# Eight block products for the heads beside passes, a ring of five row steps, and a rearranged opening

## The edit

For heads 10 to 31 (`FEW` = 10) the ten block products become eight: sums of products that two result blocks share are accumulated in one PSUM bank, copied by ScalarE to the other bank (`share`), and completed there by products of differences, of kernel blocks (`tdiff`, formed once in DRAM at the start and loaded per head) and of row-pair blocks (`xdiff`, formed by GpSimd). These eight products stand at four places of the slot instead of two. The ring of `x` rows has five steps; rows of steps 5 to 7 are loaded after the store of the step five before. From step 2 on, `transpose_h`, `round_h` and `split_h` are done in the slot of the step's normalisation, ahead of its last `gate_up`. In the opening, 38 transposes whose result nobody reads stand around the first transposes of context, the first loads of `x` go from ScalarE's queue to SyncE's behind the first Toeplitz load, the first activation stands ahead of the data, and head 0 has its query transposes ahead of its last convolution block.

```diff
-    YW = DIAG * 2 * HD + DIAG
+    YW = DIAG * 2 * HD
-    ACC_STEPS = 6
+    ACC_STEPS = 5
+    FEW = LAG + 1
+    SHARED = 6
+    y_at = [sum(SHARED if h >= FEW else LB for h in range(g)) for g in range(H + 1)]
...
+        def closing(s):
+            return post_of(s) if s >= LAG else None
...
+            def load_x(n):
                 if n >= ACC_STEPS:
                     sp.wait_ge(stored, ROW_INC * BB * (n - ACC_STEPS + 1))
-                wait(sp, x_stats, n * BB)
...
+            def load_differences(g):
+                sp.wait_ge(y_ready, y_at[g])
+                sp.dma_start(tdiff[:, 0:2 * P], toeplitz(g, D1, 2 * P)).then_inc(tdiff_loaded, 16)
+                sp.dma_start(tdiff[:, 2 * P:3 * P], toeplitz(g, D2, P)).then_inc(tdiff_loaded, 16)
...
             load_toep(0)
+            for bb in range(BB):
+                for b in range(BLOCK_BATCHES):
+                    sp.dma_start(batch_of(acc_of(0, bb), b), batch_rows(x, 0, bb, b)).then_inc(x_loaded[bb], 16)
             load_toep(1)
+            sp.wait_ge(kdiff_ready, 3)
+            sp.dma_start(kpad[:, KROW:KALL], kp[:, KROW:KALL]).then_inc(kdiff_written, 16)
...
+            def differences(g):                                            # GpSimd
+                pool.wait_ge(y_ready, y_at[g])
+                pool.wait_ge(kv_ready, g + 1)
+                w = B * PAIRS
+                x = kv[g % 2]
+                nc.gpsimd.tensor_tensor(xdiff[:, 0:2 * w], x[:, 0:2 * w], x[:, w:3 * w], ALU.subtract)
+                nc.gpsimd.tensor_tensor(xdiff[:, 2 * w:3 * w], x[:, 0:w], x[:, 2 * w:3 * w],
+                                        ALU.subtract).then_inc(xdiff_ready, 1)
...
+            def share(g, first):                                           # ScalarE
+                act.wait_ge(y_ready, y_at[g] + (2 if first else 4))
+                act.wait_ge(y_evac, y_at[g] + (0 if first else 3))
+                a, b = (ps[:, Y_BANK + i, 0:B * PAIRS] for i in range(2))
+                nc.scalar.activation(*((b, a) if first else (a, b)), ACT.Copy).then_inc(y_evac, 1)
...
-            for bb in range(BB):
-                for b in range(BLOCK_BATCHES):
-                    act.dma_start(batch_of(acc_of(0, bb), b), batch_rows(x, 0, bb, b)).then_inc(x_loaded[bb], 16)
+            act.wait_ge(consts_ready, 1)
+            nc.scalar.activation(idle[:, :], minus_half[:, :], ACT.Copy)
...
+            def convolve_few(g, part):                                     # TensorE
...
+                if part == 0:
+                    pe.wait_ge(toep_loaded[g % 2], toep_count(g))
+                    pe.wait_ge(kv_ready, g + 1)
+                    pe.wait_ge(y_evac, y_at[g])
+                    product(0, t_of(0), x_of(0), True, True).then_inc(y_ready, 1)
+                elif part == 1:
+                    pe.wait_ge(y_evac, y_at[g] + 1)
+                    product(0, t_of(1), x_of(1), False, True).then_inc(y_ready, 1)
+                elif part == 2:
+                    pe.wait_ge(tdiff_loaded, 32 * (g - FEW + 1))
+                    pe.wait_ge(xdiff_ready, g - FEW + 1)
+                    pe.wait_ge(y_evac, y_at[g] + 2)
+                    product(0, t_less(1), x_less(0), False, True).then_inc(y_ready, 1)
+                    product(1, t_of(2), x_of(2), False, True).then_inc(y_ready, 1)
+                else:
+                    pe.wait_ge(y_evac, y_at[g] + 4)
+                    product(1, t_less(2), x_less(2), False, True).then_inc(y_ready, 1)
+                    product(0, t_less(0), x_less(1), False, False)
+                    product(0, t_of(0), x_of(3), False, False)
+                    product(0, t_of(3), x_of(0), False, True).then_inc(y_ready, 1)
...
+            warm(10)                           # idle transposes of ident into GATE_BANK
             transpose_c(0)
+            warm(28)
...
-                if g is not None:
-                    for j in range(LB if late else LB - 1):
+                if few(g):
+                    convolve_few(g, 0)
+                elif g is not None:
+                    for j in range(LB if late and not closing_row(s) and s > 0 else LB - 1):
                         convolve(g, j)
+                if s == 0:
+                    transpose_q(query_of(s))
+                    convolve(g, LB - 1)
...
                     gate_up(p, 0, 0)
+                if few(g):
+                    convolve_few(g, 1)
...
                     gate_up(p, 0, 1)
+                if few(g):
+                    convolve_few(g, 2)
                 down(last, 0)
...
                 down(last, 1)
...
-                if g is not None and not late:
+                if few(g):
+                    convolve_few(g, 3)
+                elif g is not None and not late:
                     convolve(g, LB - 1)
...
+                if closing(s) is not None:
+                    transpose_h(closing(s))
                 if p is not None:
                     gate_up(p, 1, 1)
```

More of the change, by code:

```diff
@@ L60, in xattn_ffn, with toeplitz @@
     blocks_to = [BB * sum(len(steps) for _, steps in PASSES[:p]) for p in range(len(PASSES) + 1)]
+    FEW = LAG + 1
+    SHARED = 6
+    y_at = [sum(SHARED if h >= FEW else LB for h in range(g)) for g in range(H + 1)]
     KROW = PAD + L + 1
-    kpad_dram = nc.dram_tensor("kpad", (H, KROW), F32)
+    D1, D2, D3 = KROW, KROW + 3 * P, KROW + 5 * P
+    KALL = KROW + 7 * P
+    kpad_dram = nc.dram_tensor("kpad", (H, KALL), F32)
     kpad = kpad_dram.ap()
-    toeplitz = bass.AP(tensor=kpad_dram, offset=0, ap=[[KROW, H], [1, P], [1, L]])
+    def toeplitz(g, at, count):
+        return bass.AP(tensor=kpad_dram, offset=g * KALL + at, ap=[[1, P], [1, count]])
     gu_dram = nc.dram_tensor("gu_parts", (GROUPS, 2, P, GU_W), F32R).ap()
@@ L86, in xattn_ffn @@
         kv = [sb(f"kv{i}", [P, JB * PAIRS]) for i in range(2)]
+        xdiff = sb("xdiff", [P, 3 * B * PAIRS])
         toep = [sb(f"toep{i}", [P, L]) for i in range(2)]
+        tdiff = sb("tdiff", [P, 3 * P])
         cT = sb("cT", [P, JB * STEP_HEADS * CW])
@@ L101, in xattn_ffn @@
         minus_half = sb("minus_half", [P, 4])
-        kp = prod[0:H, 0:KROW]
-        k_loaded = prod[0:H, KROW:KROW + L]
-        dcol = prod[0:H, KROW + L:KROW + L + 1]
+        idle = sb("idle", [P, 4])
+        kp = prod[0:H, 0:KALL]
+        k_loaded = a_full[0:H, 0, :]
+        dcol = a_full[0:H, 1, 0:1]
         ps = stack.enter_context(nc.psum_tensor("ps", [P, 8, 512], F32))
@@ L114, in xattn_ffn @@
         kp_ready = sem("kp_ready")
+        kdiff_ready = sem("kdiff_ready")
         kpad_written = sem("kpad_written")
+        kdiff_written = sem("kdiff_written")
         c_loaded = [sem(f"c_loaded{i}") for i in range(BB)]
@@ L118, in xattn_ffn @@
         toep_loaded = [sem(f"toep_loaded{i}") for i in range(2)]
+        tdiff_loaded = sem("tdiff_loaded")
         wnat_loaded = [sem(f"wnat_loaded{i}") for i in range(WNAT)]
@@ L139, in xattn_ffn @@
         kv_ready = sem("kv_ready")
+        xdiff_ready = sem("xdiff_ready")
         y_ready = sem("y_ready")
@@ L219, in hidden_of @@
             n = post_of(s - 2) if s - 2 < LAG - 1 else None
-            return n if n is not None else post_of(s - 1) if s - 1 >= LAG - 1 else None
+            return n if n is not None else post_of(s - 1) if s == LAG else None
+        def closing(s):
+            return post_of(s) if s >= LAG else None
         def context_of(s):
@@ L229, in averaged, with few, toep_count, closing_row @@
             n = s // STEP_HEADS + 1
-            return n if s % STEP_HEADS == 1 and n < STEPS else None
+            return n if n < STEPS and s % STEP_HEADS == (1 if n < ACC_STEPS else 2) else None
+        def few(g):
+            return g is not None and g >= FEW
+        def toep_count(g):
+            return sum(32 if few(h) else 16 for h in range(g % 2, g + 1, 2))
         def multiplied_in(s):
             return head_of(s) if s != LAG - 1 else None
+        def closing_row(s):
+            return s in (LAG - 1, LAG)
         def held_in(s):
@@ L269, in xattn_ffn @@
             t_order += [("w",) + gu for gu in prepared(s, 2)]
+            if closing(s) is not None:
+                t_order += [("h", closing(s), bb) for bb in range(BB)]
         t_at = {key: i for i, key in enumerate(t_order)}
@@ L305, in load_rows @@
                         sp.dma_start(batch_of(cnat[:, bb, :], b), batch_rows(ctx, n, bb, b)).then_inc(c_loaded[bb], 16)
+                if n < ACC_STEPS:
+                    load_x(n)
+            def load_x(n):
                 if n >= ACC_STEPS:
                     sp.wait_ge(stored, ROW_INC * BB * (n - ACC_STEPS + 1))
-                wait(sp, x_stats, n * BB)
                 for bb in range(BB):
+                    sp.wait_ge(x_loaded[bb], ROW_INC * n)
                     for b in range(BLOCK_BATCHES):
@@ L313, in load_toep @@
             def load_toep(g):
-                wait(sp, y_ready, (g - 1) * LB)
-                src = toeplitz[g:g + 1, :, :].rearrange("o m x -> (o m) x")
```

(129 more changed lines are left out.)

## What the kernel has to compute

```python
def attention(x, ctx):                 # x, ctx: (8, 256, 512); q = layernorm(x)
    kv  = einsum('bhil,bhjl->bijhl', ctx_heads, ctx_heads)       # 32 heads of 8 rows
    y   = irfft(rfft(kv, 1024) * rfft(ssm_kernel, 1024))[..., :512]   # causal convolution
    out = y + kv * D
    return einsum('bijhl,bhil->bjhl', out, q_heads)
x = x + attention(x, ctx)
gate, up = split(einsum('bsh,oh->bso', layernorm(x), w_gate_up))      # 2 x 2048 wide
x = x + einsum('bsi,hi->bsh', silu(gate) * up, w_down)
```

## The kernel as it stood

| what | before |
|---|---|
| time, median of 3 runs | 771.15 us (770.01 to 772.24) |
| the profiled execution's own time | 771.68 us |
| its span in the trace | 769.4 us |
| TensorE matmul busy | 741.0 us (96%), 3392 instructions |
| VectorE, ScalarE, GpSimd busy | 379.5, 230.8, 169.1 us |
| share of TensorE in the chain that ended last | 91% (L788 45%, L809 22%, L770 18%, L734 5%) |
| TensorE busy in 200 to 600 us of the span | all of each window |
| mean granted clock of TensorE | 0.997 |

### Its profile

One profiled execution on the slowest core, in us unless ns is written; L12 is line 12 of the kernel. 1 busy time (PEld: TensorE's weight loads), 2 busy tenths in 40 slices (PEclk: granted clock), 3 DMA queues, 4 the chain that ended last, 5 costly groups with the idle time before them and its releaser, 6 DMA issues.

```text
span 769.4 us, 9074 instructions
## 1 busy us (share of the span) xinstructions
PE 741.0 (96%) x3392; PEld 601.2 (78%) x3392; DVE 379.5 (49%) x514; ACT 230.8 (30%) x642; POOL 169.1 (22%) x154
## 2 busy tenths in 40 slices
PE   5897999999999999999999999999999999999996
PEld 3675778888888888888888888888888878888884
DVE  2889666565564545546345455545434532222222
ACT  2555434433343232332233222322222111111110
POOL 3423231112220222122122222212221111111110
PEclk9999999999999999999999999999999999999999
DMA  6142664676548854653345642634444446445522
GB/s 187 54 123 64 217 239 158 209 252 218 187 156 258 301 218 151 239 163 127 156 178 178 219 172 74 221 135 178 178 165 164 164 169 210 170 167 217 214 113 55
DMA packets 45499, 134.96 MB, mean 175 GB/s; under 512 B 6480, under 2 KB 14672, under 8 KB 37264
## 3 DMA queue, kind: packets, MB, share of 16 engines
q1 hardware_dynamic: 40368, 108.63, 40.7%
q10 hardware_dynamic: 5088, 25.76, 8.7%
HBM read 104.92 MB, written 29.44 MB: 175 GB/s over the span
## 4 chain that ended last, share of the span: by engine, by line
PE 91%; issue 3%; DVE 2%; ACT 2%; POOL 1%; POOLq 0%; DVEq 0%; ACTq 0%
PE ps L788 45%; PE ps L809 22%; PE ps L770 18%; PE ps L734 5%; POOL kv L408 0%; ACT qT L473 0%; ACT qT L472 0%; ACT ysb L452 0%; DVE prod L577 0%; DVE hT_lo L646 0%; DVE prod L573 0%; DVE oT L595 0%; ACT ysb L453 0%; ACT hT_hi L480 0%; DVE a_full L659 0%
## 5 line engine op out<-in xcount | busy, mean ns | idle before, releaser
L788 PE MATMUL ps<-hT_hi,gu_hi 128*128 128x512 f32 x512 | 209.7, 410 | 3.4 <-DVE hT_lo L646 3.4
L788 PE MATMUL ps<-hT_hi,gu_lo 128*128 128x512 f32 x512 | 199.8, 390 | 0.0
L788 PE MATMUL ps<-hT_lo,gu_hi 128*128 128x512 f32 x512 | 199.4, 389 | 0.0
L421 POOL TENSOR_TENSOR a_lo<-a_full,a_hi 128x512 fp32r<-128x512 f32 x64 | 82.2, 1284 | 514.6 <-ACT a_hi L503 514.6
L770 PE MATMUL ps<-kv,toep 128*128 128x288 f32 x640 | 171.8, 417 | 7.3 <-POOL kv L410 3.4
L770 PEld LDWEIGHTS ps<-kv,toep 128*128 128x128 f32 x640 | 119.7, 193 | 46.4 <-ACT ysb L454 12.6
L659 DVE TENSOR_TENSOR a_full<-ps,a_full 128x512 f32<-128x512 f32 x64 | 44.3, 692 | 196.6 <-PE ps L788 196.6
L668 DVE TENSOR_TENSOR acc<-ps,acc 128x512 f32<-128x512 f32 x128 | 88.2, 689 | 103.0 <-PE ps L809 103.0
L788 PEld LDWEIGHTS ps<-hT_hi,gu_hi 128*128 128x128 f32 x512 | 96.2, 188 | 23.5 <-DVE hT_lo L646 3.8
L788 PEld LDWEIGHTS ps<-hT_hi,gu_lo 128*128 128x128 f32 x512 | 96.1, 188 | 20.9
L788 PEld LDWEIGHTS ps<-hT_lo,gu_hi 128*128 128x128 f32 x512 | 96.3, 188 | 19.9
(11 more groups left out here) (48 smaller groups left out, 486.0 us busy)
## 6 DMA issues: line engine op xcount, KB each, us to landing
gu_hi<-gu_parts SPq DMA_DIRECT2D x24, 1024.0 KB, 7.2
gu_lo<-gu_parts SPq DMA_DIRECT2D x24, 1024.0 KB, 9.3
d_hi<-d_parts SPq DMA_DIRECT2D x24, 512.0 KB, 3.5
d_lo<-d_parts SPq DMA_DIRECT2D x24, 512.0 KB, 4.4
toep<-kpad SPq DMA_DIRECT2D x32, 256.0 KB, 3.5
wnat<-in_L_ffn_w_gate_up SPq DMA_DIRECT2D x32, 256.0 KB, 3.6
gu_parts<-gu_hi ACTq DMA_DIRECT2D x8, 1024.0 KB, 3.9
gu_parts<-gu_lo ACTq DMA_DIRECT2D x8, 1024.0 KB, 6.7
```

The lines of the kernel that those rows point to most:

```text
L421: nc.gpsimd.tensor_tensor(lo, a_full[:, c, 0:columns(p)], hi.bitcast(F32), ALU.subtract).then_inc(a_split, 1)
L788: ins = nc.tensor.matmul(ps[:, UP_BANK if up else GATE_BANK, 0:columns(p)], w_gu[w % 2][a][:, at:at + P], hT_cols(b, steps[0], 0, columns( ...
```

## Forecast, written ahead of the run

The prediction took TensorE's matmul stream to set the pace. Its terms, 22 us for records, less 3.5 for cuts, plus 2.5 for the earlier split and 1 for the opening, gave 22 us: about 749 us, range 742 to 757.

## Timing with the edit

Faster: a run takes 3.0% less time than it did.

The changed kernel takes 747.69 us (median of 4 runs, 747.16 to 749.18) against 771.51 us for the kernel before in the same set of runs: ratio 0.9699, 95% interval 0.9686 to 0.9711. The forecast was 749 us, 742 to 757. The profiled execution took 747.16 us and its span is 745.4 us, 24.0 us less than before.

What follows compares the result with a forecast made beforehand.

Steps and rivals of the forecast that it cites:

- TensorE's stream sets the pace: TensorE, matmul row full from 200 to 600 us and 91% of the chain: what its stream loses comes off the end.
- 88 records at 0.25 us, 22 us: Main term: heads 10 to 31 lose two of ten convolution products each, 44 products or 88 records, giving 22 us.
- 3.5 us given back because the convolution is cut into four pieces instead of two: Convolution to next matmul: about 0.1 us a step, 44 more steps take back some 3 to 4 us.
- 2.5 us from splitting hidden rows a slot earlier: Hidden rows split a slot earlier end most of TensorE's 3.4 us wait for hT_lo; counted as 2.5 us.
- 1 us from the opening, perhaps through the idle transposes: Head 0's twenty records took 8.08 us against 5.17 later; idle transposes may save part, counted as 1 us.
- Copies between banks hidden behind the matmuls: ScalarE copies of about 0.4 us hide behind a `gate_up` half or two `down` blocks, about 2.7 us.

## Afterwards

### Why the prediction was right, and which of its terms were not

The main cause of the measured outcome is the one forecast: TensorE's stream sets the pace, and the heads that lie between the matmuls of the passes lost 88 records of convolution (two records for each of two products in 22 heads). With ten products a head put back, at the two places of the slot where they had stood, and the rest of the change kept, the kernel took 770.7 us, the same as the kernel before (ratio 1.0001, 0.9991 to 1.0011). With two idle products added to each of these 22 heads it took 768.68 us, 21.0 us more than the changed kernel's 747.69.

- **88 records at 0.25 us, 22 us: right, 0.7 us too high.** Two neighbouring heads lie 21.23 us apart in the changed kernel and 22.20 in the one before, with the same other work: 0.97 us a head, 0.2425 a record, 21.3 us in all.
- **3.5 us given back because the convolution is cut into four pieces instead of two: this step failed.** The 0.1 us per cut had been read behind one group of twelve records, as a remainder of 2.99 us against twelve assumed steps of 0.24, and taken 44 times (which would be 4.4 us, not 3.5). With the step of 0.2425 us the remainder is 0.08 us, and it did not stand behind the other group of the same slot: its eight records started at 307.58 and the transposes behind them at 309.52, 8 x 0.2425. Behind the second product of the changed kernel it is 0.02 us (the second matmul behind it starts 0.73 us after it, which is two records and one step of 0.23). The whole slot shows that the head's saving is that of its four records, so the two further cuts cost nothing that can be seen.
- **2.5 us from splitting hidden rows a slot earlier: this step failed.** The wait for `hT_lo`, 3.4 us in two places before, did go: at the end through the earlier split of the last step, at the first pass because head 9's last convolution block now stands between the first step's transposes and the first `gate_up`. But in two slots the moved transposes now stand right behind the weight transposes, whose PSUM banks they need, and TensorE waits 2.9 us for VectorE's `d_lo` there. With one of the two steps put back a slot later, that wait went from 2.9 to 1.4 us and the time to 745.99 us, 1.7 us less. At equal points of the two profiled executions the last step gained 1.9 us and head 9's order 0.6 (two shorter waits came in the place of the one that went), while each of the two places lost about 1.8: two neighbouring slots that elsewhere became 2 us shorter became 0.3 and 0.2 us shorter there. So about 1 us was lost where 2.5 had been counted; the forecast asked what the transposes had waited for and not what they would wait for in their new place.
- **1 us from the opening, perhaps through the idle transposes: the term was too small and the cause wrong.** Head 2 starts 1.8 us earlier, and at head 6 the lead is still 1.7. Without the idle transposes the kernel took 747.76 us, so they bring nothing that can be seen: they let head 0's first twelve records run in 3.16 us instead of 5.76, but delay their start by 1.5 us, and the query's transposes that follow have to wait for their rows until about 16 us either way. That the gain comes from the query's transposes and their evacuation standing ahead of head 0's last block (VectorE's first multiplication starts at 19.94 us instead of 22.12) is read from the two traces; no run separated it from the other changes of the opening.
- **Copies between banks hidden behind the matmuls: right.** No matmul of the eight products waits for anything in the trace, and ScalarE's busy time rose by 12 us without touching the stream.

The point came out 1.3 us high, and that it came so near is luck, as errors of both signs cancelled: a loss of 3.5 us did not happen and the opening gave 0.7 us more, while the earlier split brought 3.6 us less and the records 0.7 us less. Two things were in no term. A wait of TensorE for an evacuation at head 10, 0.6 us in the kernel before, went as well. And 0.5 us of the lead, which came between the starts of heads 6 and 7, belongs to the two profiled executions and not to the change: in that of the kernel before the granted clock was 0.50, the lower of its two levels (1.2 GHz), from 61.7 to 65.1 us, after TensorE had stood idle for 1.4 and 1.5 us with eight transposes between; in that of the changed kernel, with the same two waits, it stayed at 1.00 (four of the five other runs of the changed program had such a stretch there). These terms make 21.3 - 1.1 + 1.7 + 0.6 + 0.5 = 23.0 us against the span's 24.0; the last 1.0 us lies in steps of 0.2 us and less in the slots of heads 10 to 31, and its cause is open.

### What to carry to other kernels

Where one engine's stream is full, price a change by the distance of two equal points of that stream, a slot apart, and not by what is left over at one boundary: a remainder of a tenth of a microsecond behind one group of matmuls need not stand behind the next. When a transpose or any PSUM user is moved, ask which banks its neighbours hold at the new place and who has yet to read them. And warm-up work ahead of a chain pays only if that engine's step is the one that ends last there.

### What was not expected of the hardware

GpSimd's subtractions slow VectorE, though VectorE waits for none of them by a semaphore. With them, VectorE's normalisation of the hidden rows into `xn` took 1043 ns on average instead of 543, and its multiplications of `ysb` with `qT` 1470 and 1333 ns instead of 1224 and 952 in the kernel before; VectorE's busy time rose by 29.6 us, of which three small operations of the opening make 1.4. With the subtractions cut to four columns it fell back to 543, 1252 and 972 ns, and the time by 1.2 us. The operations that read PSUM as one operand (`acc`, 689 ns before and 688 after) and the reduction (2278 ns in both) did not change.

The Trainium skill, "SBUF — State Buffer", section "Who interferes with whom", states that VectorE and GpSimd share one pair of SBUF ports, that a VectorE instruction with two SBUF inputs contends with a GpSimd instruction that reads SBUF, that `tensor_scalar` can contend through its two-port mode, and that `tensor_reduce` never does on this chip. By that rule the multiplications stretch, the normalisation may, and the reduction and the additions from PSUM do not; the trace agrees in all four.

Here it cost little, because VectorE is not the engine that sets the pace: 26.7 us of its busy time were worth 1.2 us of the kernel's.
